# Layer 0's products in a PSUM bank, and four instead of five banks for layer-1 results, in an fp32 recommender tower

### What is the reference?

```python
def _cin_layer(X0, Xi, W, b):
    H = W.shape[0]
    F0_, Fi = (X0.shape[1], Xi.shape[1])
    Wr = W.reshape(H, F0_, Fi)
    return jnp.einsum('hjk,bjd,bkd->bhd', Wr, X0, Xi) + b[None, :, None]
X0 = embedded_features            # 1024 x 39 x 16, gathered from 39 tables
Xi = X0
for W, b in Ws:                   # three layers of 128 outputs
    Xi = _cin_layer(X0, Xi, W, b)
    res.append(Xi.sum(axis=2))
z = jnp.concatenate(res, axis=1)
...
h = jnp.concatenate([z, dense_ctx], axis=1)
h = jnp.maximum(h @ W_top1 + b_top1, 0.0)
h = jnp.maximum(h @ W_top2 + b_top2, 0.0)
y = h @ W_top3
```

### What was edited?

The two SBUF buffers for layer 0's products go. The product is written to one PSUM bank, from which ScalarE makes the high part and VectorE the low part. As there is one buffer, a product waits until the high part and the low part before it are done. All eight PSUM banks were in use, so the ring of layer-1 results has four banks in place of five. In the first block the low part comes ahead of the next product; in the later blocks it did so before. The low part also waits for the layer-0 matmuls of two chunks back.

```diff
--- before.py
+++ after.py
@@ -48,7 +48,7 @@
 ACT_GROUPS = 2 * len(ACT_CHUNKS)
 DVE_TERMS = 2 * sum(len(FIELDS[c]) for c in DVE_CHUNKS)
 
-PARTS = 5
+PARTS = 4
 SLOTS = 5
 
 PRODUCT_AT = {2 * c - 1: c for c in range(1, CHUNKS0)}
@@ -109,7 +109,6 @@
         own = sb("own", [P, TILE])
         own_part = sb("own_part", [P, PART])
 
-        prods = [sb(f"prods{i}", [ROWS0, COLS]) for i in range(2)]
         prods_hi = [sb(f"prods_hi{i}", [ROWS0, COLS], F32R) for i in range(2)]
         prods_lo = [sb(f"prods_lo{i}", [ROWS0, COLS], F32R) for i in range(2)]
         x1_hi = [sb(f"x1_hi{i}", [P, COLS], F32R) for i in range(2)]
@@ -128,6 +127,7 @@
         y = sb("y", [1, GROUP])
 
         parts = [ps(f"part{i}", [P, 512]) for i in range(PARTS)]
+        ps_prods = ps("ps_prods", [P, 512])
         ps_x1 = ps("ps_x1", [P, 512])
         ps_misc = ps("ps_misc", [P, 512])
         ps_top = ps("ps_top", [P, 512])
@@ -364,7 +364,7 @@
                 if k >= 2:
                     act.wait_ge(s_l0, k - 1)
                 r = rows0(c)
-                act.activation(prods_hi[k % 2][0:r, :], prods[k % 2][0:r, :], ACT.Copy).then_inc(s_high, 1)
+                act.activation(prods_hi[k % 2][0:r, :], ps_prods[0:r, :], ACT.Copy).then_inc(s_high, 1)
 
             def store_x0t(m):
                 act.wait_ge(s_turned, m + 1)
@@ -494,19 +494,22 @@
             def product(m, c):
                 k = CHUNKS0 * m + c
                 dve.wait_ge(s_shifted[k % SLOTS], shifted_count(k))
-                if k >= 2:
-                    dve.wait_ge(s_low, k - 1)
+                if k:
+                    dve.wait_ge(s_high, k)
+                    dve.wait_ge(s_low, k)
                 r = rows0(c)
                 g, blk = divmod(m, BLOCKS)
-                dve.tensor_tensor(prods[k % 2][0:r, :], x0_shifted[0:r, k % SLOTS, :],
+                dve.tensor_tensor(ps_prods[0:r, :], x0_shifted[0:r, k % SLOTS, :],
                                   x0[g % 2][0:r, blk * COLS:(blk + 1) * COLS], ALU.mult).then_inc(s_prods, 1)
 
             def low(m, c):
                 k = CHUNKS0 * m + c
                 dve.wait_ge(s_high, k + 1)
                 dve.wait_ge(s_prods, k + 1)
+                if k >= 2:
+                    dve.wait_ge(s_l0, k - 1)
                 r = rows0(c)
-                dve.tensor_tensor(prods_lo[k % 2][0:r, :], prods[k % 2][0:r, :], prods_hi[k % 2][0:r, :].bitcast(F32),
+                dve.tensor_tensor(prods_lo[k % 2][0:r, :], ps_prods[0:r, :], prods_hi[k % 2][0:r, :].bitcast(F32),
                                   ALU.subtract).then_inc(s_low, 1)
 
             def split_x1(m):
@@ -554,9 +557,9 @@
             dve.tensor_tensor(w1_lo[:], w1_raw[:, 0:NF, :], w1_hi[:].bitcast(F32), ALU.subtract).then_inc(s_w1lo, 1)
             product(0, 0)
             for c in range(CHUNKS0):
+                low(0, c)
                 if c + 1 < CHUNKS0:
                     product(0, c + 1)
-                low(0, c)
             split_x1(0)
             sum_x1(0)
             product(1, 0)
```

### Where does the old version spend its time?

One profiled execution on the slowest core, in us unless ns is written; L12 is line 12 of the kernel. 1 busy time (PEld: TensorE's weight loads), 2 busy tenths in 40 slices (PEclk: granted clock), 3 DMA queues, 4 the chain that ended last, 5 costly groups with the idle time before them and its releaser, 6 DMA issues.

```text
span 1435.9 us, 22684 instructions
## 1 busy us (share of the span) xinstructions
PE 1307.8 (91%) x6420; PEld 1044.4 (73%) x6420; DVE 1038.4 (72%) x2952; ACT 958.8 (67%) x3093; POOL 1004.5 (70%) x988
## 2 busy tenths in 40 slices
PE   4189998999989998999999999899989999999996
PEld 3157776877777776787778777777767877788775
DVE  2069887678885887858876788858878587867870
ACT  1047876578774886758765787747867586766881
POOL 7777887867688768876787676877688545544561
PEclk9589999999999999999999999999999999999998
DMA  6145554453654355445455536543564355535441
GB/s 216 23 106 124 109 117 111 103 114 71 143 116 95 86 113 136 105 87 110 100 118 114 114 72 141 123 94 83 113 137 106 84 106 125 120 82 118 86 80 30
DMA packets 66105, 151.84 MB, mean 106 GB/s; under 512 B 17788, under 2 KB 23172, under 8 KB 65178
## 3 DMA queue, kind: packets, MB, share of 16 engines
q0 software_dynamic: 28416, 86.47, 32.3%
q1 hardware_dynamic: 37564, 63.93, 15.8%
HBM read 10.22 MB, written 0.00 MB: 7 GB/s over the span
## 4 chain that ended last, share of the span: by engine, by line
PE 73%; DMA 7%; POOL 6%; issue 5%; DVE 4%; ACT 4%; SPq 1%; DVEq 0%; POOLq 0%; ACTq 0%
PE part L638 18%; PE part L642 16%; PE part L639 16%; PE ps_top L661 5%; DMA terms<-terms 4%; POOL gathered L283 4%; DVE terms L537 3%; PE ps_x L621 3%; PE ps_misc L652 3%; PE ps_x L618 3%; PE ps_x L619 3%; ACT terms L400 2%; PE ps_top L673 2%; DMA x_shifted<-x 1%; POOL terms L311 1%
## 5 line engine op out<-in xcount | busy, mean ns | idle before, releaser
L400 ACT ACTIVATE terms<-part,x_t 128x128 f32<-128x128 f32 x2560 | 699.2, 391 | 322.4 <-PE part L642 307.9
L537 DVE SCALAR_TENSOR_TENSOR terms<-part,x_t,terms 128x128 f32<-128x128 f32 x2304 | 636.0, 341 | 223.8 <-PE part L642 218.5
L638 PE MATMUL part<-w_hi,x_hi 128*128 128x512 f32 (+1 forms) x1280 | 524.9, 410 | 11.1 <-DVE terms L537 8.3
L642 PE MATMUL part<-w_hi,x_lo 128*128 128x512 f32 (+1 forms) x1280 | 501.8, 392 | 0.0
L639 PE MATMUL part<-w_lo,x_hi 128*128 128x512 f32 (+1 forms) x1280 | 501.3, 392 | 0.0
L283 POOL DMA_INDIRECT gathered<-in_tbl,ids x312 | 350.9, 1125 | 89.0 <-issue 82.1
L302 POOL TENSOR_TENSOR terms<-terms 128x640 f32<-128x640 f32 x128 | 216.0, 1688 | 255.3 <-DMA terms<-terms 254.0
L638 PEld LDWEIGHTS part<-w_hi,x_hi 128*128 128x128 f32 x1280 | 243.8, 190 | 91.8 <-DVE terms L537 37.2
L642 PEld LDWEIGHTS part<-w_hi,x_lo 128*128 128x128 f32 x1280 | 243.2, 190 | 52.9 <-DVE x_lo L514 0.3
L639 PEld LDWEIGHTS part<-w_lo,x_hi 128*128 128x128 f32 x1280 | 244.6, 191 | 43.5
L501 DVE TENSOR_TENSOR prods<-x_shifted,x 117x512 f32<-117x512 f32 (+1 forms) x224 | 176.3, 787 | 63.2 <-DMA x_shifted<-x 63.1
(11 more groups left out here) (55 smaller groups left out, 922.7 us busy)
## 6 DMA issues: line engine op xcount, KB each, us to landing
terms<-terms POOLq DMA_DIRECT2D x128, 640.0 KB, 8.5
x_shifted<-x SPq DMA_DIRECT2D x640, 78.0 KB
gathered<-in_tbl,ids POOLq DMA_INDIRECT x312
x<-x SPq DMA_DIRECT2D x14, 312.0 KB
pair_sums<-in_w SPq DMA_DIRECT2D x1, 2496.0 KB, 9.7
w<-in_w SPq DMA_DIRECT2D x1, 2496.0 KB, 15.9
wt<-in_wt SPq DMA_DIRECT2D x1, 768.0 KB, 17.3
wt<-in_wt SPq DMA_DIRECT2D x1, 512.0 KB, 12.9
```

Of the source, the lines that this page charges most:

```text
L400: ins = act.activation(terms[p][q][:, (begin + k) % TERMS, :], part[:, k * H:(k + 1) * H], ACT.Copy, scale=x0_t[n % 2][:, 2 * p + q, j:j + 1])
L537: dve.scalar_tensor_tensor(out=total, in0=parts[group_of(n, p, c, q) % PARTS][:, k * H:(k + 1) * H], scalar=x0_t[n % 2][:, 2 * p + q, j:j ...
L638: pe.matmul(out, hi, w1_hi[:, f, :], start=True, stop=False)
L642: pe.matmul(out, lo, w1_hi[:, f, :], start=False, stop=True).then_inc(s_part, 1)
```

### What were the times without the change?

| what | value |
|---|---|
| device time, median of 3 | 1437.58 us (1432.92 to 1437.67) |
| profiled execution, its own time | 1437.68 us |
| span of the profile | 1435.9 us |
| TensorE matmuls busy | 1307.8 us (91%) |
| VectorE busy | 1038.4 us (72%) |
| ScalarE busy | 958.8 us (67%) |
| GpSimd busy | 1004.5 us (70%) |
| mean granted TensorE clock | 0.969 |

### What happened to the run time?

Change in run time: +0.5%.

The changed kernel takes 1445.65 us (median of 20 runs; the kernel before 1437.79 us, median of 20): a ratio of 1.005, 95% interval 1.0032 to 1.0067, so +7.9 us. The forecast was slower, by 36 us.

What follows compares the result with a forecast made beforehand. TensorE was taken to set the pace, held up where layer-1 groups need emptied banks. 1437.6 + 37 (VectorE's banks) + 8 (ScalarE's stores) - 10 (low part) + 1 (start) = about 1474 us, range 1425 to 1520.

Steps and rivals of the forecast that it cites:

- The price of the bank: TensorE's waits for emptied layer-1 banks, four in place of five: +37 us for VectorE's, about +8 us for ScalarE's.
- The direction: Whole kernel: slower, with a chance of 0.72, against 0.18 faster and 0.1 same.
- The mechanism of the lost bank: Layer-1 groups: the first group of a VectorE step now waits for VectorE, one group earlier, 0.70 us in TensorE's spacing.
- ScalarE's stores: Layer-1 banks emptied by ScalarE: its extra stores should add about +8 us.
- The low part: VectorE, layer 0: 0.10 to 0.17 us saved 224 times, on the path in about half of the chunks: -10 us.
- The product's wait: VectorE, layer 0: the product must wait for the low part just ahead, giving back an estimated third of the saving.
- The sum itself: Whole kernel: 1437.6 + 37 + 8 - 10 + 1 = about 1474 us.
- The strongest way to the other side: VectorE's shorter low part frees banks earlier, fifth bank not missed: up to 30 us less, about 1410 us; faster 0.18.

### Why was the prediction right in direction and wrong in size?

The forecast was 1474 us, +36 us; the change measured 1445.65 us, +7.9 us (ratio 1.005, 1.0032 to 1.0067). The main cause of the outcome: the lost bank makes the kernel slower, by 14.4 us when it alone was taken away, and the rest of the change gives about half of that back. The price of the bank was the term of the sum that was mis-sized. The direction holds with five slots for the shifted copies of X0; with seven slots in both kernels, 1430.01 us with the change and 1427.45 us without, no difference can be told.

**The mechanism of the lost bank was right.** A group is the three matmuls that fill one bank; VectorE empties the two groups of every second step. The forecast said that TensorE's stop moves from the second group of a VectorE step to the first. After the change a first group waited 0.40 us, until VectorE's terms of two steps back were nearly done, and the weight loads of new groups stood 100.9 us before VectorE's terms (37.2 us before).

**Its price was wrong: 45 us forecast (37 for VectorE's banks, 8 for ScalarE's stores, the latter without a working), 14.4 us measured** with four banks as the only edit. The step that failed counted the added stops in full and put what they take away elsewhere at nothing. In that run the matmuls' waits for banks rose by 27.5 us (23.2 VectorE's, 4.3 ScalarE's), but their waits at the pair sums (TensorE's matmuls over the sums that GpSimd makes) fell from 31.7 to 13.2 us: a TensorE that is held up at the banks arrives later at a wait that it had anyway. The longest stops, most of them at the pair sums, had also been followed by stretches at half the granted clock; of six such stretches in the profile before, four shorter ones were left, and the mean granted clock was 0.974 to 0.978 in place of 0.967 to 0.973. An estimate from the starts of the matmuls, with what a stop costs the next matmuls, gives +42 us for stops at banks, close to the forecast's 45, -22 us at the pair sums and -9 us for the clock: 11 of the 14.6 us by which the stretch from block 1 to block 31 grew. The clock's share is not shown by itself, as no run held it fixed. With a low part that copies its one SBUF input and so disturbs GpSimd less, the pair-sum waits were only 17.2 us with five banks, and there going from five banks to four cost 31.0 us (1450.95 against 1419.99 us).

**The low part: 10 us of gain were forecast, from VectorE's own time. The route was another.** The low part did become shorter by about what the forecast took, 843 to 678 ns. But its two SBUF inputs also held up GpSimd: with the one-input low part GpSimd's busy time fell by 70 us (1004.5 to 934.8) and the time by 19.3 us with five banks. TensorE's waits for VectorE's banks did not fall (8.3 to 15.1 us), those at the pair sums did (31.7 to 17.2 us). With four banks the same edit brought 2.7 us (14.4 against 11.7 us above the kernel before), which is not clear of noise. So the change has its shorter low part just where it is worth least: TensorE then waits for the banks of which one was given up.

In the kernel before, the low part with its two SBUF inputs takes 670 to 2310 ns, with the change, from PSUM, 669 to 692 ns, and with one SBUF input 666 to 690 ns. The Trainium skill, "SBUF — State Buffer", section "SBUF: two separate sides", says that a VectorE operation with two SBUF inputs and a GpSimd operation that reads SBUF take the same port pair in turn, each for a whole instruction. The spread, and its end where one input is left in SBUF, agree with that.

**The product's wait was too small in the sum.** With a single buffer the product has to wait for the low part just ahead of it on VectorE. A third of the 0.10 to 0.17 us saved was allowed for that; it is 0.21 us (the product starts 0.81 us after the low part, 0.60 us without the wait). With five banks and the products in SBUF, one buffer with these waits cost 8.0 us by itself. With four banks no such cost was seen.

**The sum itself.** It added the parts as if each had a stretch of its own. They act on the same waits: alone, the bank is +14.4 us and the one-input low part -19.3 us; with both the kernel is 11.7 us slower than before, where the sum of the two would have been 4.9 us faster.

**The strongest way to the other side** was that VectorE's shorter low part would make up for the bank. It did not: with four banks a low part that short was worth 2.7 us against the bank's 14.4.

### What carries over to other kernels?

Before adding up the price of a shallower ring and the gain of a shorter instruction, look for the wait that both feed: a stop that is added ahead of an existing wait is partly free, and a wait that is taken away behind a new stop is worth little (the bank cost 31.0 us where the later wait was short and 14.4 us where it was long; the shorter low part brought 19.3 us with five banks and 2.7 us with four). A long stop of TensorE may cost more than its own length: the matmuls behind it began 0.43 us apart in place of 0.23 until the clock rose. When a buffer moves from SBUF to PSUM, count what the SBUF then holds: two more slots of prefetch brought the changed kernel from 7.9 us above the kernel before to 11.6 us below it. In a short ring, the order in which the reader empties two banks matters: emptying the first one two terms earlier gave 9 us with four banks, though each step took VectorE longer.

### What did the runs show that was not expected?

- The product got slower (787 to 892 ns on average) when the low part stopped disturbing GpSimd, with the output in PSUM and in SBUF alike (890 ns). Its shortest instance rose only from 671 to 684 ns, its median from 683 to 701 ns, and its longest is 2226 ns (2057 before); of the 192 instances of 117x512, 40 took over 800 ns before and 75 after: the rise is in stretched instances, not in the operation. That collisions with GpSimd move from the low part to the product fits this, and was not shown by itself.
- A wait on the instruction just ahead costs VectorE 0.21 us between two 117x512 operations, though both stand in order on one engine.
- Between 120 and 1390 us the kernel before ran six stretches at half the granted clock (0.50), each beginning at a TensorE stop of 2.6 to 5.0 us; the changed kernel, with more stops in all, ran three.
- The slots of the shifted copies were worth 12 us to the kernel before, where VectorE waited only 6.8 us for them between start and end. One of these waits, of 4.01 us, stood just ahead of the 5.01 us stop of TensorE at 1222.89 us.
